# Fourier layers: inverse y transform in pairs on halves of the array rows, and the next chunk's transforms between the strips

## What was changed

The inverse y transform of two channels now uses 48 rows of contraction, and two of them stand in rows 0 to 47 and 64 to 111 of the PE array, each with 128 output columns (both halves of y) and a bank of its own. A relu tile then holds both halves of y for two channels, so the head becomes a pair of matmuls on rows 0 to 63 and 64 to 127 into two banks, and a `fwd_y` matmul has 48 moving columns and no accumulation. The transposes of `z` take 128 columns instead of 96 (groups padded to 64). The next chunk's inverse x matmuls (strips 0 to 3) and its turning of `z` (strips 4 to 7) are put between the eight strips, and its first inverse y pair before the end of the chunk. The head's weights in `hw`, `head_w` and `w2wide` double in size. Cut to its core:

```diff
+    inv, fwd = np.zeros((2, 64, YH, 2, 32)), np.zeros((YH, 2, 32, 2, 24))
     for h in range(YH):
         ys = slice(32 * h, 32 * h + 32)
-        inv, fwd = np.zeros((96, 128)), np.zeros((128, 96))
-        for o in range(4):
-            inv[24 * o:24 * o + 12, 32 * o:32 * o + 32] = (w * np.cos(ay))[:, ys]
-            inv[24 * o + 12:24 * o + 24, 32 * o:32 * o + 32] = (-w * np.sin(ay))[:, ys]
-            fwd[32 * o:32 * o + 32, 24 * o:24 * o + 12] = np.cos(ay)[:, ys].T / S
-            fwd[32 * o:32 * o + 32, 24 * o + 12:24 * o + 24] = -np.sin(ay)[:, ys].T / S
-        _part(f"inv_y{h}", inv)
-        _part(f"fwd_y{h}", fwd)
+        for o in range(2):
+            inv[:, 24 * o:24 * o + 12, h, o] = (w * np.cos(ay))[:, ys]
+            inv[:, 24 * o + 12:24 * o + 24, h, o] = (-w * np.sin(ay))[:, ys]
+            fwd[h, o, :, o, 0:12] = np.cos(ay)[:, ys].T / S
+            fwd[h, o, :, o, 12:24] = -np.sin(ay)[:, ys].T / S
+    _part("inv_y", inv.reshape(128, 128))
+    _part("fwd_y", fwd.reshape(128, 48))
...
-        w2wide = sb("w2wide", [CH, LAYERS, CH, 32])
+        w2wide = sb("w2wide", [CH, LAYERS, CH // 2, YH, 2, 32])
...
-                    for g in range(OG):
-                        c = (l * OG + g) * NQ
-                        ins = pe.matmul(bank[HEAD_W % 2][:, c:c + NQ], w2wide[:, l, 4 * g:4 * g + 4].rearrange("p o y -> p (o y)"), q1t[0:CH, :])
+                    for g in range(2 * OG):
+                        c = (l * 2 * OG + g) * NQ
+                        ins = pe.matmul(bank[HEAD_W % 2][:, c:c + NQ], w2wide[:, l, g].rearrange("p h o y -> p (h o y)"), q1t[0:CH, :])
...
-                dve.tensor_copy(w2wide[:, :, :, :].rearrange("p l o y -> p (l o) y"),
-                                grow(w2raw[:, :, :].rearrange("p l o -> p (l o)"), 2, 32))
+                for h in range(YH):
+                    dve.tensor_copy(w2wide[:, :, :, h].rearrange("p l g o y -> p (l g) o y"),
+                                    grow(w2raw[:, :, :].rearrange("p l (g o) -> p (l g) o", o=2), 3, 32))
...
-        hw = sb("head_now", [128, OG * NQ, 32])
+        hw = sb("head_now", [128, 2 * OG * NQ, 32])
...
-            inverse_x(pe, w, -LEAD, 0)
-            turn_z(pe, w, -LEAD // 2, -LEAD // 2 - 1)
+            for i in range(8):
+                inverse_x(pe, w, i - LEAD, i, 0)
+            first = 8 if last else 4
+            for og in range(first):
+                turn_z(pe, w, og + 8 - LEAD, og, 7 - LEAD)
+            inv_y(pe, w, first + 8 - LEAD, 0, first + 7 - LEAD)
+            for og in range(first, OG):
+                turn_z(pe, w, og + 10 - LEAD, og, 7 - LEAD)
...
+        def inverse_x(pe, w, j, i, ch):
+            p, c = divmod(i, 2)
+            rhs = inv_in[0:112, bass.ds(ch * PPC + p, 1)].rearrange("p a k o -> p (a k o)")
+            w[1](j)
+            pe.matmul(ring[(j + PHASE) % 4][:, 0:384], C("inv_x_im" if c else "inv_x_re", 112), rhs).then_inc(full, 1)
+
+        def turn_z(pe, w, j, og, z_last):
+            w[0](z_last)
+            w[1](j)
             for p in range(PPC):
-                rhs = inv_in[0:112, bass.ds(ch * PPC + p, 1)].rearrange("p a k o -> p (a k o)")
-                for c in range(2):
-                    w[1](j)
-                    pe.matmul(ring[j % 4][:, 0:384], C("inv_x_im" if c else "inv_x_re", 112), rhs).then_inc(full, 1)
-                    j += 1
-
-        def turn_z(pe, w, j, z_last):
-            w[0](z_last)
-            for og in range(OG):
-                w[1](j)
-                for p in range(PPC):
-                    ins = pe.transpose(ring[j % 4][0:96, 128 * p:128 * p + 128],
-                                       z[:, p, 4 * og:4 * og + 4].rearrange("p o c k -> p (o c k)"), C("ident"))
-                ins.then_inc(full, 1)
-                j += 1
+                ins = pe.transpose(ring[(j + PHASE) % 4][:, 128 * p:128 * p + 128], z[:, p, 2 * og:2 * og + 2].rearrange("p g n -> p (g n)"), C("ident"))
+            ins.then_inc(full, 1)
+
+        def inv_y(pe, w, j, og, zt_last):
+            w[0](zt_last)
+            for i in range(2):
+                w[1](j + i)
+                r = slice(64 * i, 64 * i + 48)
+                c = COL["inv_y"][0]
+                pe.matmul(ring[(j + i + PHASE) % 4][:, :], cst[r, c:c + 128], zt[r, og]).then_inc(full, 1)
...
-            def inv_y(k):
-                slot(k)
-                if k % 2 == 0:
-                    taken(k // 2 - 8)
-                pe.matmul(b(k)[:, :], C(f"inv_y{k % 2}", 96), zt[:, k // 2]).then_inc(full, 1)
+                return ring[(j + PHASE) % 4]
+
+            def y_item(og):
+                if og == 0:
+                    return -2 if last else -6
+                return per * (og - 1)
 
             wait_for(m, pe, q_in, 2 * n + 1)
-            inv_y(0)
-            inv_y(1)
-            for k in range(2 * OG):
-                if k + 2 < 2 * OG:
-                    inv_y(k + 2)
-                og, h = k // 2, k % 2
-                taken(k)
-                ins = pe.matmul(qb[h][:, :], hw[:, NQ * og:NQ * og + NQ].rearrange("p q y -> p (q y)"), r[:, k % 4],
-                                start=(og == 0), stop=(og == OG - 1))
-                if og == OG - 1:
-                    ins.then_inc(q_full, 1)
-                if not last:
-                    if h == 0 and og >= 2:
-
-                        wait_for(m, pe, ya if og % 2 == 0 else yd, (l * CHUNKS + ch) * 4 + og // 2)
-
-                    for p in range(PPC):
-                        ins = pe.matmul(yb[og % 2][:, 96 * p:96 * p + 96], r[:, k % 4, 128 * p:128 * p + 128], C(f"fwd_y{h}"),
-                                        start=(h == 0 and p == 0), stop=(h == 1 and p == PPC - 1))
-                    if h == 1:
-                        ins.then_inc(y_full, 1)
-            j = 2 * OG
-            z_last = j + 7
-            if ahead:
-                inverse_x(pe, w, j, ch + 1)
-                j += 8
+            for og in range(OG):
+                if og + 1 < OG:
+                    inv_y(pe, w, y_item(og + 1), og + 1, y_item(og) + 1)
+                for i in range(2):
+                    k = 2 * og + i
+                    if og == 0 or i == 1 or og + 1 == OG:
+                        taken(y_item(og) + i)
+                    for h in range(YH):
+                        rows = slice(64 * h, 64 * h + 64)
+                        ins = pe.matmul(qb[h][:, :], hw[rows, NQ * k:NQ * k + NQ].rearrange("p q y -> p (q y)"), r[rows, k % 4],
+                                        start=(k == 0), stop=(k == 2 * OG - 1))
+                        if og == OG - 1 and i == 1:
+                            ins.then_inc(q_full, 1)
+                    if not last:
+                        if i == 0 and og >= 2:
+                            wait_for(m, pe, ya if og % 2 == 0 else yd, (l * CHUNKS + ch) * 4 + og // 2)
+                        for p in range(PPC):
+                            ins = pe.matmul(yb[og % 2][:, 96 * p + 48 * i:96 * p + 48 * i + 48], r[:, k % 4, 128 * p:128 * p + 128], C("fwd_y"))
+                        if i == 1:
+                            ins.then_inc(y_full, 1)
+                if ahead:
+                    j = per * og + (2 if og + 1 < OG else 0)
+                    for i in range(2):
+                        if og < 4:
+                            inverse_x(pe, w, j + i, 2 * og + i, ch + 1)
+                        else:
+                            turn_z(pe, w, j + i, 2 * og + i - 8, 4 * 3 + 3)
+            j = per * (OG - 1) + (2 if ahead else 0)
             if last:
                 if ahead:
-                    turn_z(pe, w, j, z_last)
+                    inv_y(pe, w, j, 0, 4 * 4 + 3)
                 return
             wait_for(m, pe, ya, n * 4 + 4)
             wait_for(m, pe, yd, n * 4 + 4)
+            fx_first = j
...
+        def take_y(e, relu, me, f, j, og):
+            i = (j + me) % 2
+            e.wait_ge(full, f + j + i + 1)
+            relu(r[:, (2 * og + i) % 4], ring[(j + i + PHASE) % 4][:, :]).then_inc((ta, td)[me], 1)
...
+                    take_y(e, relu, me, f, per * og, og + 1)
+                take_fwd(og)
+                if ahead:
+                    j = per * og + (2 if og + 1 < OG else 0)
+                    for i in range(2):
+                        if og < 4:
+                            take_z(e, copy, me, f, j + i, 2 * og + i)
+                        else:
+                            take_zt(e, copy, me, f, j + i, 2 * og + i - 8)
```

More of the change, by code:

```diff
@@ L295, in _ @@
                 dve.wait_ge(filled, HEAD_W + 1)
-                dve.tensor_copy(m["head_w"][:, :, :], bank[HEAD_W % 2][:, 0:128].rearrange("p (l c) -> p l c", l=LAYERS)).then_inc(taken, 1)
+                dve.tensor_copy(m["head_w"][:, :, :], bank[HEAD_W % 2][:, 0:256].rearrange("p (l c) -> p l c", l=LAYERS)).then_inc(taken, 1)
                 for h in range(YH):
@@ L330 @@
 HEADPART = PLAN_MIX + BLOCKS + PLAN_TURN
-LEAD = 16
+LEAD = 18
 FULL, SHORT = 40, 32
```

(108 more changed lines are left out.)

## The computation

```python
B, S, L, M1, M2 = 32, 64, 4, 12, 12        # batch, grid side, layers, kept frequencies
for i in range(L):
    x_ft = rfft2(h)                        # h: (B, 32 channels, 64, 64)
    lo = einsum('bixy,ioxy->boxy', x_ft[:, :, :M1, :M2], w_lo[i])
    hi = einsum('bixy,ioxy->boxy', x_ft[:, :, -M1:, :M2], w_hi[i])
    x1 = irfft2(lo and hi in place, zero elsewhere)
    x1 = relu(conv1x1(x1, w1[i], b1[i]))
    h = h + conv1x1(x1, w2[i], b2[i])
h = relu(conv1x1(h, q1)); h = conv1x1(h, q2)
# then: attention, a routed feed-forward, a similarity attention, a product-key memory
```

## Baseline

| | |
|---|---|
| median of three runs | 3058.71 us |
| the profiled execution's own time | 3055.75 us |
| its span in the trace | 3053.9 us |
| mean granted TensorE clock | 0.915 |
| PE busy, share of the span | 88% |
| VectorE / ScalarE busy | 58% / 42% |

### One profiled run, no edit

The page is one execution under the profiler, slowest core; times in us unless marked ns, Lnnn a source line. Parts: engine busy times, 40 slices in busy tenths (PEclk is TensorE's granted clock), DMA queues, the critical chain, the costliest instruction groups (busy, mean ns, idle before and its releaser), DMA issues. The chain is left out here.

```text
span 3053.9 us, 65133 instructions
## 1 busy us (share of the span) xinstructions
PE 2676.9 (88%) x23275; PEld 2051.1 (67%) x23275; DVE 1770.8 (58%) x5237; ACT 1273.6 (42%) x2245; POOL 1197.6 (39%) x1069
## 2 busy tenths in 40 slices
PE   5999999998999999666628999999999989999994
PEld 3666666666666744532217888888888888888884
DVE  1243234324432433556687888778878787888742
ACT  0142223222322333124315655555665555566562
POOL 2010001000100000000057777777777777777774
PEclk9999979997999799557758999999999999999996
DMA  2100010001000000000141111111121111112111
GB/s 80 63 1 0 0 64 1 0 0 64 1 0 0 2 0 0 5 2 1 48 133 50 45 49 49 48 49 49 49 51 48 50 48 48 49 49 51 48 49 38
DMA packets 45580, 105.63 MB, mean 35 GB/s; under 512 B 22963, under 2 KB 23283, under 8 KB 44595
## 3 DMA queue, kind: packets, MB, share of 16 engines
q0 software_dynamic: 33792, 69.27, 8.9%
q1 hardware_dynamic: 11510, 32.37, 3.1%
HBM read 101.04 MB, written 0.53 MB: 33 GB/s over the span
## 5 line engine op out<-in xcount | busy, mean ns | idle before, releaser
L2045 POOL DMA_INDIRECT me_got<-in_table,me_rows x1024 | 1111.4, 1085 | 319.4 <-issue 311.5
L1734 PE MATMUL me_bank<-me_tab,me_wt 128*128 128x128 f32 x4096 | 581.6, 286 | 21.9 <-ACT me_wt L1746 20.1
L1734 PEld LDWEIGHTS me_bank<-me_tab,me_wt 128*128 128x128 f32 x4096 | 505.9, 194 | 61.0 <-issue 46.2
L1720 PEld LDWEIGHTS me_bank<-me_split,me_spread 128*128 128x128 bf16 x6144 | 392.9, 99 | 83.7 <-issue 17.2
L1720 PE MATMUL me_bank<-me_split,me_spread 128*128 128x128 bf16 x6144 | 435.1, 221 | 12.6 <-DVE me_split L1691 12.6
L1746 ACT ACTIVATE me_wt<-me_bank 128x512 f32<-128x512 f32 x512 | 305.4, 597 | 312.0 <-PE me_bank L1725 309.0
L1740 ACT ACTIVATE me_penalty<-me_bank,me_threshold 128x512 bf16<-128x512 f32 x512 | 351.8, 687 | 169.1 <-PE me_bank L1710 162.8
L357 POOL TENSOR_SCALAR mixw<-mixw,const 128x4608 f32<-128x4608 f32 x4 | 47.7, 11925 | 718.9 <-DMA mixw<-in_mixw 718.9
L759 DVE TENSOR_SCALAR relu<-bank 128x512 f32<-128x512 f32 x128 | 88.6, 692 | 406.6 <-PE bank L536 406.6
L536 PE MATMUL bank<-zt,const 96*128 96x512 f32 x512 | 261.9, 603 | 11.4 <-DVE mixed L719 8.1
L556 PEld LDWEIGHTS bank<-const,relu 128*128 128x128 f32 x1536 | 201.0, 191 | 92.4 <-issue 92.4
(11 more groups left out here) (317 smaller groups left out, 3847.9 us busy)
## 6 DMA issues: line engine op xcount, KB each, us to landing
mixw<-in_mixw SPq DMA_DIRECT2D x4, 4608.0 KB, 13.8
me_got<-in_table,me_rows POOLq DMA_INDIRECT x1024
me_got<-in_spread SPq DMA_DIRECT2D x1, 2048.0 KB, 7.4
const<-in_const SPq DMA_DIRECT2D x1, 658.5 KB
xin<-in_xin SPq DMA_DIRECT2D x1, 536.0 KB
me_got<-in_table,me_rows_cls POOLq DMA_INDIRECT x32
out_h<-h SPq DMA_DIRECT2D x1, 512.0 KB, 4.4
tok_const<-in_tok_const SPq DMA_DIRECT2D x1, 194.0 KB, 2.3
```

The lines of the kernel that those rows point to most:

```text
L1720: pe.matmul(bank[DS[n % 2]][:, 128 * i:128 * i + 128], spread[:, 4 * (n % BATCHES) + i, :], split[k][:, tokens(n)], start=(i == 0 and k == ...
L1734: ins = pe.matmul(o, wt[:, n % 2, 128 * i:128 * i + 128], tab[:, d, 4 * b + i, :], start=(b == 0 and i == 0), stop=(b == BATCHES - 1 and i ...
L2045: pool.indirect_dma_start(got[:, hd, j, :], None, io["table"], bass.IndirectOffsetOnAxis(rows[:, side, hd, j:j + 1], 0)).then_inc(gathered ...
```

## Expected

PE was taken as the bound in the Fourier layers' strips. The terms -112 + 72 - 15 + 18 + 10 = -27 us gave about 3031 us; predicted 3030 us, range 2960 to 3075 us.

## Timing with the edit

About level: a run takes 0.25% more time than it did.

The changed kernel takes 3059.82 us (median of 20 runs, 3058.01 to 3065.32 us); the kernel before, run beside it, takes 3054.94 us (20 runs, 3041.35 to 3060.09 us). The ratio is 1.0025 with a 95% interval of 1.0016 to 1.0034: slower by 0.25%, where 3030 us had been forecast. Six of the 20 runs of the kernel before lie between 3041 and 3051 us and the others above 3054 us; no trace here shows why.

What follows compares the result with a forecast made beforehand.

Steps and rivals of the forecast that it cites:

- The inverse y stream: In the Fourier layers' strips, two 64-row matmuls side by side halve the inverse y stream, removing about 112 us.
- The changes of shape: In the layers' strips, alternating array shapes costs 0.16 us per switch; 448 switches make some 72 us.
- The preparation: Ahead of the layers, 64 head-weight records become 128, 13.8 us more, plus about 4 us for building wider weights.
- Idle time given back: PE's 11.4 us idle ahead of inverse y and a like amount ahead of turning z largely go: 15 us back.
- Head weights and head sums: In the layers, larger head weights and later waits for the head's sums add about 10 us.
- The shorter forward y stream: In the strips, forward y matmuls halve their columns but still load 128 weight columns; no gain expected.
- The rival of the forecast: Strips: each switch also exposes the second tile's weight load, 0.109 us more, 49 us, giving 3080 us; chance of slower 0.20.

## Afterwards

### Why the prediction was wrong: two near-equal sums, and a wait that the change left in place

The forecast was 27 us less, by a sum of five terms. The kernel came out 5 us slower (3059.82 us against 3054.94 us). That lies within the stated range of 2960 to 3075 us but on the other side of the kernel before, for which the chance given was 0.20. No single term turned the sign: two large terms nearly cancel, and every term but the preparation came out worse than forecast. The main cause of the measured outcome is the price of mixing shapes in the array: the borders between 64-row pairs and full-row matmuls cost about 80 us, most of the 103 us that the pairs gained. The largest miss of the forecast is the idle time, 2 us back instead of 15 us.

The change replaces each two full-row matmuls of inverse y by a pair of 64-row matmuls that share the array. A chunk of a layer has eight strips, each with one such pair, two pairs for the head and, in the first three layers, eight full-row forward y matmuls of two passes.

**The inverse y stream: right in kind, a little less than forecast.** Two 64-row matmuls side by side were to take 112 us off. With inverse y alone put back on all rows the kernel took 3165.52 us, 106 us more; about 3 of these belong to changes of shape that this kernel adds in the last layer's last chunk.

**The changes of shape: right in kind, a little small; the main cause of the measured outcome.** Where the kernel before had only full-row matmuls in a strip, the changed one alternates between 64-row pairs and full-row matmuls, four times per strip in the first three layers and twice in the last. The forecast priced 0.16 us for each of 448, 72 us in all; the last chunk of the last layer has none, so they are 432. The price had been read from a stage in which 64-row pairs alternate with 64-column pairs, and it carried over to full-row matmuls. The strip shows 0.73 us for four changes (5.02 us against 4.29 us streamed), and the last layer 0.40 us for two. Twelve chunks of eight strips at 0.73 us and three at 0.40 us make about 80 us, more than three quarters of what the pairs had gained. With the two head pairs of a strip merely put one behind the other, 192 changes fewer and nothing else, the kernel took 3029.2 us, 31 us less, which is 0.16 us per change. The Trainium skill, "TensorEngine Tiling (Array Packing)", section "Key Properties", states that changing the tiling mode, not just the tile, drains the engine; the trace agrees in that each change costs, 0.16 to 0.20 us, but no row shows whether a drain or a weight load that cannot hide makes up that time.

**The preparation: right.** The 64 additional records and the second copy for the head's weights had been priced at 18 us. The first layer's mixing starts 14.7 us later in the profiled execution, which had a short burst at nearly twice the pace there, and 17 us later in four other kernels with the same preparation. With half of these matmuls left out the kernel took 3045.02 us, 14.8 us less.

**Idle time given back: the step that failed.** The forecast took 15 us off because PE's idle time ahead of inverse y (11.4 us) and of the turning of `z` would "largely go" once the next chunk's work stood between the strips. The rows of the turning, before and after, and that of inverse y after:

```profile
L513 PE MATMUL bank<-const,z 128*96 128x128 f32 x512 | 59.0, 273 | 10.5 <-DVE z L657 9.2 <-ACT z L746 1.2
...
L518 PE MATMUL bank<-const,mixed_w 128*128 128x128 f32 x512 | 67.2, 276 | 4.6 <-DVE mixed_w L675 3.7 <-ACT mixed_w L772 0.9
...
L527 PE MATMUL bank<-zt,const 48*128 48x512 f32 x512 | 148.5, 638 | 22.8 <-DVE qacc L713 7.8 <-DVE mixed L745 6.0 <-DVE zt L681 3.4
```

The turning's idle time did fall, from 10.5 to 4.6 us. That ahead of inverse y rose to 22.8 us; 7.8 us of these are waits for the head's sums, counted below, and the other 15.0 us are still more than 11.4 us. So 2 us came back and not 15 us. The row of the kernel before had told why: 8.1 of the 11.4 us waited for `mixed`, the taking of the forward result, which stands directly ahead of the next chunk in both kernels, and PE still waits up to 1.0 us there at each chunk's end. The rise comes from the layers' starts, where the first pairs now wait for `zt` and the first relu: 7.0 us against 1.4 us in the four layers together. With the next chunk's work put back behind the strips and all else as changed, the gap at the chunk's end is the same (0.99 against 1.00 us), the first three layers take the same (905.0 against 905.6 us), and the kernel takes 3059.77 us.

**Head weights and head sums: too small.** The forecast allowed 10 us. The larger head weights hold each layer's mixing back by 4.3 us in all (4.94, 4.28, 4.28 and 3.54 us of wait, against 3.87, 3.21, 3.21 and 2.47 us). In the last layer VectorE now adds the head's sums behind the next chunk's first relu, and PE waits for these sums at three chunk ends, 7.8 us together; behind two of these waits the strip also loses about 1.9 us at a lower clock. That makes 16 us, or 15 us without the 1.1 us of the first layer, which the later start of its mixing already holds. That the order of VectorE's work is the cause is read from the kernel and the waits; no run put the additions back.

The sum, as forecast and as measured:

| term | forecast, us | measured, us |
|---|---|---|
| inverse y in pairs | -112 | -103 |
| changes of shape | +72 | +80 |
| idle time given back | -15 | -2 |
| preparation, in the profiled execution | +18 | +15 |
| head weights and head sums | +10 | +15 |
| behind the layers | none | +2 |
| sum | -27 | +7 |

The spans differ by 3.5 us and the medians by 4.9 us; the measured terms come from different runs and strips, so their sum is good to a few us only. The 2 us behind the layers are no effect of the change: that stage took 1826.3 to 1830.5 us in the five kernels of the experiments, none of which touches it, against 1827.3 us in the kernel before and 1829.7 us in the changed one.

**The shorter forward y stream: nearly right.** Nothing was expected of half the columns. Back at 96 columns the kernel took 3065.78 us, 6 us more, of 63 us that a stream-bound matmul would have cost. A pass takes 0.107 us with 48 columns and hardly more with 96. The forecast also leaned on the preparation's 0.216 us for a record with four columns, without noting that the preparation runs at about half the strips' pace (0.87 us for a record of 512 columns there, 0.43 us in the strips); halved, that row gives 0.108 us, the same pace again. The Trainium skill, "TensorE: Matmul & The Clock Gate", section "LDWEIGHTS (loading the stationary operand)", gives the load's time as columns divided by 1.2, in ns, and says that it does not depend on the contraction; 128 columns make 107 ns by it, an estimate that the strips of this trace meet.

**The rival of the forecast**, by which the kernel would end slower at 3080 us, had each change also expose a second weight load, 0.27 us in all; the runs show 0.16 to 0.20 us. The kernel ended slower all the same, by the terms above.

### What to carry to other kernels

Packing two half-height matmuls into the array pays by the streams that it merges and costs by the borders that it makes: count the places where pairs meet full-row matmuls, price each from the trace, and order the work so that equal shapes stand together before anything else is tuned; here that order alone took 31 us off. When idle time is to be won back, read what released it and check that the change moves that instruction, not only the work around it. A forecast of one per cent that is the difference of two terms four times as large deserves a chance near even, and the small terms decide its sign.

### What the runs showed of the hardware that had not been expected

**A short wait of PE can cost more than itself.** In the last layer of the changed kernel PE stands idle for 2.94 us at a chunk's end, and the next strip takes 6.17 us (1131.24 to 1137.41 us) instead of 4.27 us:

```profile
1131.24 1.80 PE L527 MATMUL bank<-zt,const 48*128 48x512 f32 x4 [2.94 <-DVE qacc L713]
1132.36 3.63 PE L559 MATMUL bank<-relu,head_now 64*128 64x512 f32 x8
1135.92 1.56 PE L512 MATMUL bank<-inv_in,const 112*128 x4
1137.41 1.13 PE L527 MATMUL bank<-zt,const 48*128 48x512 f32 x4
```

The windows of this stretch, and behind them one of the kernel with half of the preparation's head weights (stretch, its length in us, busy time of PE, PEld, DVE, ACT and POOL, granted clock, DMA share, GB/s):

```profile
1127.00:1131.00 4.00, 1.30 (x7) 0.30 (x4) 2.58 (x4) 1.03 (x2) 0.00 (x0) 1.00 0.00 0
1131.00:1136.00 5.00, 4.76 (x13) 3.13 (x13) 0.69 (x1) 0.60 (x1) 0.00 (x0) 0.66 0.00 0
1136.00:1141.00 5.00, 5.00 (x19) 2.22 (x20) 1.50 (x2) 1.41 (x2) 0.00 (x0) 1.00 0.00 0
...
1205.00:1210.00 5.00, 4.99 (x24) 2.38 (x26) 1.38 (x2) 1.20 (x2) 0.00 (x0) 1.00 0.00 0
...
1193.00:1197.00 4.00, 4.00 (x14) 1.64 (x12) 0.69 (x1) 0.60 (x1) 0.00 (x0) 0.57 0.00 0
```

Behind the idle 2.94 us the granted clock is 0.66 on average, a mix of the full 2.4 GHz and the lower 1.2 GHz, and then full again; the strip loses 1.9 us. A second wait of 2.89 us does the same (6.16 us). Behind the third, of 2.01 us, the clock stays at 1.00. The length of the wait alone does not decide it: at the same third place the kernel with half of the preparation's head weights waits 2.02 us and has a granted clock of 0.57 behind it (the last row), and the kernel with both groups' heads together waits 2.85 us at the second place and keeps 1.00. The Trainium skill, "TensorE: Matmul & The Clock Gate", section "What's actually happening", describes a gate that grants TensorE's clock by how busy it has recently been; these rows agree in that the clock falls behind stretches in which PE stood idle, but they do not show what decides between the waits.

**A granted clock of 1.00 is not always a full clock.** The first layer's mixing, in the changed kernel and in the kernel with the next chunk's work behind the strips:

```profile
123.34 30.93 PE L448 MATMUL bank<-spec,mixw 64*64 64x32 f32 x576 [4.94 <-DVE head_now L794]
...
125.68 30.93 PE L448 MATMUL bank<-spec,mixw 64*64 64x32 f32 x576 [4.93 <-DVE head_now L797]
```

```profile
125.00:159.00 34.00, 34.00 (x558) 31.81 (x556) 8.09 (x14) 7.49 (x14) 0.00 (x0) 0.50 0.13 43
...
126.00:159.00 33.00, 33.00 (x578) 31.98 (x577) 6.73 (x12) 6.57 (x13) 0.00 (x0) 1.00 0.07 20
```

The same work takes the same 30.93 us under a granted clock of 0.50 in the one record and of 1.00 in the other. Of the two, only the changed kernel's execution had the burst in its preparation; its record holds the fall of the clock behind it, while that of the other reads 1.00 at the same lower pace. So the mean granted clocks of 0.903 and 0.915 do not tell which execution ran faster, and a stretch ahead of the first recorded fall of the clock is better judged by the pace of a known matmul.
